# Attention plus routed experts on one core: the engine and the place of a pair's weight copies

### Which function is being tuned?

```python
xn = _layernorm(x, axis=-1)
x = x + _L0_attn_ref(xn, ...) + _L0_ffn_ref(xn, ...)

# the experts: the four best of 32 for each token
vals, idx = jax.lax.top_k(gf, K)
w = jax.nn.softmax(vals, axis=-1)
...
h1 = jnp.einsum('th,efh->tef', tf, w1) + b1
h = _swiglu(h1)          # min(glu, 7) * sigmoid(1.702 * glu) * (clip(lin, -7, 7) + 1)
hw = h * combine[:, :, None]
out = jnp.einsum('tef,ehf->th', hw, w2) + combine @ b2
```

### What was edited?

The two weight copies of a pair, and the registers that pick the experts for them, leave ScalarE's program. VectorE makes the copies instead, with the same wait, from the registers that it already holds. On ScalarE the copies for pair n + 3 stood last in the turn, behind tile_E of pair n; on VectorE they stand first in the turn, ahead of tile_G of pair n + 2. VectorE's loop starts two turns earlier.

```diff
-            def tile_W(n):
-
-                upto(act, h_ps, n - 1)
-                for i in range(2):
-                    e = act.snap(e_reg[n // NP % 2][i][n % NP], min_val=0, max_val=E - 1)
-                    act.copy(wx[:, n % 2, i, :], w1_s[:, bass.ds(e * (2 * D), 2 * D)]).then_inc(wx_done, 1)
...
             for n in range(-T_AHEAD, PAIRS):
                 if is_pair(n + HW_AHEAD):
                     tile_S(n + HW_AHEAD)
...
                 if is_pair(n):
                     tile_E(n)
...
-                if is_pair(n + W_AHEAD):
-                    tile_W(n + W_AHEAD)
-                if n >= 0 and n % NP in (1, 3) and n + NP < PAIRS:
-                    load_experts(n % NP // 2, n // NP + 1)
...
+            def tile_W(n):
+
+                upto(dve, h_ps, n - 1)
+                for i in range(2):
+                    e = dve.snap(e_reg[n // NP % 2][i][n % NP], min_val=0, max_val=E - 1)
+                    dve.tensor_copy(wx[:, n % 2, i, :], w1_s[:, bass.ds(e * (2 * D), 2 * D)]).then_inc(wx_done, 1)
...
-            for n in range(-H_AHEAD, PAIRS):
+            for n in range(-T_AHEAD, PAIRS):
+                if is_pair(n + W_AHEAD):
+                    tile_W(n + W_AHEAD)
                 if is_pair(n + H_AHEAD):
                     tile_G(n + H_AHEAD)
                 if is_pair(n + HW_AHEAD):
```

More of the change, by code:

```diff
@@ L881, in tile_S @@
                 act.activation(sl[:, s, :], hg[:, s, :], ACT.Silu, scale=ALPHA).then_inc(sl_done, 1)
-            e_reg = [[[act.alloc_register(f"act_e{i}_{s}_{n}") for n in range(NP)] for i in range(2)] for s in range(2)]
-            def load_experts(i, rnd):
-                act.reg_load(e_reg[rnd % 2][i], plan_of(E0 + i, rnd * NP, NP))
-            def tile_W(n):
-                upto(act, h_ps, n - 1)
-                for i in range(2):
-                    e = act.snap(e_reg[n // NP % 2][i][n % NP], min_val=0, max_val=E - 1)
-                    act.copy(wx[:, n % 2, i, :], w1_s[:, bass.ds(e * (2 * D), 2 * D)]).then_inc(wx_done, 1)
             def tile_E(n):
@@ L900, in tile_E @@
                    .then_inc(y_done, 1)
[L902 to L905, removed]
             for n in range(-T_AHEAD, PAIRS):
@@ L912, in _ @@
                     tile_E(n)
-                if n == -W_AHEAD:
-                    act.wait_ge(planned, PLAN)
-                    act.wait_ge(addressed, addresses_made(BATCHES - 1, 1))
-                if is_pair(n + W_AHEAD):
-                    tile_W(n + W_AHEAD)
-                if n >= 0 and n % NP in (1, 3) and n + NP < PAIRS:
-                    load_experts(n % NP // 2, n // NP + 1)
                 if n == 40:
```

### What does the profiler show before the change?

How to read it: one execution, slowest core, us unless ns; L and a number is a source line. 1 busy time by engine, 2 the same in 40 slices (tenths; PEclk the granted TensorE clock), 3 DMA queues, 4 the chain that set the end, 5 groups by cost and what they waited for, 6 DMA issues and landing times. The chain is left out here.

```text
span 483.4 us, 9076 instructions
## 1 busy us (share of the span) xinstructions
PE 333.2 (69%) x2213; PEld 277.5 (57%) x2213; DVE 283.9 (59%) x1064; ACT 253.4 (52%) x657; POOL 252.7 (52%) x283
## 2 busy tenths in 40 slices
PE   3648636766655666657665566659989998999963
PEld 2537515655555555546555555544865875875852
DVE  5885684356666655535655544451586575686574
ACT  1676347355666655574566665555534543544430
POOL 3067777777777776000277077771000477777700
PEclk9565757599999999985999999998999999999995
DMA  6999974445444444321345344341000112111430
GB/s 183 424 401 406 357 200 142 126 121 158 135 145 141 140 146 137 88 77 56 99 140 145 103 134 131 100 109 38 1 1 0 28 50 56 51 55 53 117 99 22
DMA packets 72356, 61.83 MB, mean 128 GB/s; under 512 B 9169, under 2 KB 62834, under 8 KB 72050
## 3 DMA queue, kind: packets, MB, share of 16 engines
q1 hardware_dynamic: 61810, 43.42, 27.9%
q0 software_dynamic: 8192, 16.79, 11.7%
q10 hardware_dynamic: 2304, 1.05, 0.8%
HBM read 27.61 MB, written 33.62 MB: 127 GB/s over the span
## 5 line engine op out<-in xcount | busy, mean ns | idle before, releaser
L697 PE MATMUL big<-prob,probT 128*128 128x128 f32 x640 | 96.8, 297 | 93.7 <-issue 77.8
L441 POOL DMA_INDIRECT slots<-tt,pos x128 | 125.8, 983 | 60.1 <-issue 37.2
L697 PEld LDWEIGHTS big<-prob,probT 128*128 128x128 f32 x640 | 83.1, 203 | 107.8 <-issue 96.4
L460 POOL DMA_INDIRECT tt<-ys,back x64 | 61.4, 959 | 126.4 <-issue 113.8
L1329 DVE TENSOR_SCALAR prob<-big,b_s 128x128 f32<-128x128 f32 x160 | 55.4, 346 | 112.0 <-PE big L697 112.0
L875 ACT ACTIVATE prob<-big,bias_s 128x256 f32<-128x256 f32 x80 | 37.9, 475 | 96.4 <-PE big L687 96.3
L460 POOL DMA_INDIRECT fetched_s<-ys,back x64 | 61.1, 955 | 19.5 <-issue 18.6
L893 ACT COPY probT<-w_s 128x256 f32 x160 | 57.0, 407 | 0.0
L1331 DVE TENSOR_SCALAR prob<-big,b_s 128x128 f32<-128x128 f32 x160 | 54.7, 342 | 0.1
L706 PE MATMUL mid<-w_s,probT 128*128 x320 | 51.4, 286 | 1.4 <-DVE probT L1339 1.4
L706 PEld LDWEIGHTS mid<-w_s,probT 128*128 128x128 f32 x320 | 44.6, 202 | 1.6 <-issue 1.6
(11 more groups left out here) (198 smaller groups left out, 469.0 us busy)
## 6 DMA issues: line engine op xcount, KB each, us to landing
ys<-fetched_s SPq DMA_DIRECT2D x4, 2560.0 KB, 24.5
xg<-slots SPq DMA_DIRECT2D x160, 64.0 KB
ys<-ye SPq DMA_DIRECT2D x40, 256.0 KB
w_s<-w SPq DMA_DIRECT2D x1, 4096.0 KB
xs<-x SPq DMA_DIRECT2D x4, 512.0 KB, 4.8
w_s<-w SPq DMA_DIRECT2D x1, 2048.0 KB
slots<-tt,pos POOLq DMA_INDIRECT x128, 4.6
out<-xs SPq DMA_DIRECT2D x8, 256.0 KB, 2.5
```

What stands on the lines that cost most here:

```text
L441: pool.indirect_dma_start(slots, bass.IndirectOffsetOnAxis(pos[:, n:n + 1], 0), tt[:, n // K, :], None).then_inc(scattered[h], 16)
L460: pool.indirect_dma_start(fetched_row(4 * i + j), None, ys, bass.IndirectOffsetOnAxis(back[:, n:n + 1], 0))\
L697: last = pe.matmul(big[:, n % 2, at:at + P], wx[:, n % 2, i, P * w:P * w + P], xgT[:, n % 2, P * i:P * i + P], start=True, stop=True)
```

### How fast was the old version?

| | before |
|---|---|
| median of 3 runs | 487.82 us |
| the profiled execution, own time / span | 485.17 / 483.4 us |
| TensorE matmul, busy | 333.2 us (69%) |
| VectorE busy | 283.9 us (59%) |
| ScalarE busy | 253.4 us (52%) |
| GpSimd busy | 252.7 us (52%) |
| granted TensorE clock, mean | 0.898 of full speed |
| result copies (L899) in each 20 us from 115 to 195 us and from 245 to 325 us | 7 |

### What did the forecast say?

With the ring open, VectorE (2.27 us a pair) and, in the first half, GpSimd (2.56) were to bound the loop. At 2.36 on the mean, 80 pairs x 0.55 us = 44 us; 487.8 - 44 = 444 us, between 430 and 462.

### What happened to the run time?

Run time went down by 11.4%.

The kernel takes 431.36 us after the change, the median of 4 runs (429.2 to 434.4), against 488.0 us before (the median of 4 runs). The ratio is 0.886 (95% interval 0.879 to 0.893): 56.6 us less by the medians, 53.8 us between the two profiled executions.

The account below looks back on a forecast made before the run.

Parts of the forecast that it names:

- the ring: Expert loop before: about 1.4 us of TensorE, then 1.42 us of ScalarE, in a circle of waits the change opens.
- The period before, 2.91 us: Expert loop before: pairs follow each other 2.91 us apart, read from two rows of TensorE's first matmuls.
- The period after, 2.36 us on the mean: Expert loop after: 2.36 us a pair taken as mean, saving 0.55 us on each of 80 pairs, 44 us.
- GpSimd's bound of 2.56 us for the first half: Loop's first half: sixteen 983 ns scatters plus 0.30 us between them serve eight pairs, 2.56 us a pair.
- VectorE's bound for the rest: Expert loop after: 2.91 us less 1.34 idle plus 0.7 for copies, 2.27 us a pair on VectorE.
- the estimated 0.7: Both weight copies of a pair on VectorE, from 415 ns for an operation of that shape, starts overlapping a little.
- The attention starts earlier and is otherwise as before: Attention behind the expert loop: TensorE's work, which only starts earlier; no separate saving given.
- The way to a slower kernel: Copies and scatters exclude each other: 3.54 us a pair, 25 us more, about 513 us; chance of slower 0.04.
- a mild form: Beside the loop's first half: scatters that come late, placed in the upper part of the forecast range.

### Why was the prediction right in its direction and its mechanism, and short by 13 us in its size?

**The main cause is the place of the copies, not their engine.** Before, TensorE's first matmuls of a pair waited for a weight copy that stood on ScalarE behind two copies which themselves waited for TensorE; one turn of that ring took 2.91 us. The four combinations settle it:

| | ScalarE copies | VectorE copies |
|---|---|---|
| inside the ring | 488.0 us (before) | 514.06 us |
| one stage ahead of need | 421.52 us | 431.36 us (the change) |

Taking the copies out of the ring gains 66 us on ScalarE and 83 us on VectorE. Changing the engine costs time in either row: 26 us in the ring, 10 us out of it. (Inside the ring the places are alike but not the same: ScalarE's copies stand behind two other copies, VectorE's behind gate and product.) The prediction named the ring and said that its opening is what counts; the runs agree.

**The time: 444 us forecast, 430 to 462 given; 431.36 us measured.** It lies in the range, near its lower end. The sum was 80 pairs at 2.36 instead of 2.91 us, 44 us.

- *The period before, 2.91 us, is the step that failed.* It was read from one steady turn and taken for all. From first to last result copy the loop before took 236.9 us for 79 turns, 3.00 us each, as some turns ran at half the clock and one held ScalarE's table loads for the exponentials. Result copies of the kernel before at the loop's start and past its middle, with a table load and the matmuls behind it (timeline):

```profile
88.95 0.37 ACT L899 COPY ye<-mid 128x256 f32<-128x256 f32 x1 [0.38 <-PE mid L706]
93.40 0.37 ACT L899 COPY ye<-mid 128x256 f32<-128x256 f32 x1 [0.38 <-PE mid L706]
97.84 0.37 ACT L899 COPY ye<-mid 128x256 f32<-128x256 f32 x1 [0.38 <-PE mid L706]
100.75 0.37 ACT L899 COPY ye<-mid 128x256 f32<-128x256 f32 x1
...
212.26 1.28 ACT L881 ACT_TABLE_LOAD   x1
...
214.24 0.36 ACT L899 COPY ye<-mid 128x256 f32<-128x256 f32 x1
215.31 2.05 PE L697 MATMUL big<-prob,probT 128*128 128x128 f32 x8 [3.74 <-ACT prob L875]
...
218.67 0.37 ACT L899 COPY ye<-mid 128x256 f32<-128x256 f32 x1 [0.38 <-PE mid L706]
223.11 0.37 ACT L899 COPY ye<-mid 128x256 f32<-128x256 f32 x1 [0.38 <-PE mid L706]
227.55 0.37 ACT L899 COPY ye<-mid 128x256 f32<-128x256 f32 x1 [0.38 <-PE mid L706]
230.46 0.37 ACT L899 COPY ye<-mid 128x256 f32<-128x256 f32 x1
```

  Five of these turns take 4.43 to 4.45 us, the two behind them 2.91. The turn of the table loads, which ends at 214.24, took 5.55 us. The granted clock was 0.50 from 215 to 225 us, the lower of its two levels (1.2 GHz), after TensorE had idled 3.74 us in that turn. At half speed TensorE's work of a turn, from its first matmul to its last, took 3.32 us instead of 1.80, which is all that the turn grew by. The missing 0.09 us a pair are 7 us: these six turns add 10.3 us, and the last four, where the loop runs out, take 3.7 of it back.
- *The period after, 2.36 us on the mean, came out at 2.35 us (186.0 us in 79 turns), but its two halves were off in opposite directions, so that the mean fits by luck.* GpSimd's bound of 2.56 us for the first half measured 2.68; with the longer scatters of 1043 ns the same sum, sixteen scatters and their gaps of 0.30 us for eight pairs, gives 2.69. VectorE's bound for the rest, forecast as 2.27 us, measured 1.90: both copies together take 0.49 us and not the estimated 0.7, and the 1.57 us of other VectorE work was a mean with side work in it that ends in the loop's middle.
- *The attention starts earlier and is otherwise as before*: it holds, with 1.5 us less behind the last result copy; the loop's start brought another 1.4 us. Neither was in the sum. The rest of the gap, 56.6 against 53.8 us, is the difference between the medians and the two profiled executions.
- *The way to a slower kernel, that copies and scatters exclude each other and a copy lasts as long as a scatter (983 ns), did not come*: no copy took more than 497 ns. Its price of 513 us was also summed up wrongly: it charged 25 us for the 40 pairs beside scatters and left out the other 40, which at 2.27 us a pair give 26 us back, so that this way would have ended near 488 us. What came is a mild form. The scatters grew by 60 ns on the mean, 7.7 us in all, and the last one starts 7.5 us later. That is felt, since the loop now waits for scatters: 41.5 us of SyncE's time. With the copies on ScalarE and also early, the scatters took 989 ns, the last one started 6.7 us earlier than after the change, and the whole was 10 us faster. Of the 9.7 us between those two profiled executions 4.9 lie in the first 46 turns (2.58 us each, and the scatters' sum with 989 ns gives 2.58), 3.0 in the last 33 (1.81 us each) and 1.8 ahead of the loop.

The Trainium skill, page "SBUF — State Buffer", section "SBUF: two separate sides", says that a float32 copy from SBUF to SBUF on VectorE keeps GpSimd from writing the descriptors of its own DMAs meanwhile. This case agrees in part: the scatters last 1043 ns with VectorE's copies early and 989 ns with ScalarE's early, but with the same 160 copies on VectorE, in the slower loop with the copies behind the product, they took only 996 ns. So the copies alone don't fix the price; how they fall on the scatters matters, and no run here took that apart.

The page "Perfetto Trace Analysis" of the Trainium skill, section "Optimizing Scalar/DVE Operations", says that an operation which either engine can do is faster on VectorE where one of its performance modes applies, and that moving work to ScalarE may make sense where VectorE is saturated. The single copy agrees with the first, 297 against 407 ns, though no run here shows in which mode it ran. The kernel agrees with the second: in the last 33 turns VectorE was busy 95% of the time with the copies and 80% without them, and a turn took 1.90 us with them and 1.81 without.

### What carries over to other kernels?

When no engine is full and yet each turn has the same length, follow one turn in the timeline and look for an instruction that needs only old data but stands, in program order, behind one that waits. Moving it one stage ahead is the change that counts; test that alone, on the engine where it is, before moving it to another. Take the period from the whole loop, first to last, and not from one turn, and ask which supply becomes the next bound: here it was the scatters.

### What did the runs show of the hardware that was not expected?

A matmul turn at half clock is dear in a ring: with the clock granted at 0.50 a turn took 4.43 us instead of 2.91, in five turns of the kernel before. When the ring is open, half-clock stretches still occur: after the change the granted clock fell to 0.50 while TensorE stood idle 8.80 us up to 138.69, and from 144 us on it was full again. And GpSimd's indirect scatters, 958 or 959 ns at the median in every kernel here, can take up to 1.81 us beside a closely packed VectorE: six took 1.76 us or more after the change, and one took 1.73 us even with the copies on ScalarE; it began within a single VectorE operation of 1.23 us. So a long scatter needs no weight copy. In the slow loop with VectorE's copies behind gate and product (514.06 us), where VectorE has gaps, none beside the loop took more than 1.26 us.
